# The first expert product with the weight block stationary and the tokens moving

### What does this kernel compute?

```python
# D = 256, H = 1024, E = 8 experts, K = 2 of them for each token
w, idx = jax.lax.top_k(probs, K)
wdense = jnp.sum(jax.nn.one_hot(idx, E, dtype=w.dtype) * w[..., None], axis=-2)
h = jax.nn.silu(jnp.einsum('btd,edf->betf', xn, W1))
y = jnp.einsum('betf,efd->betd', h, W2)
out = jnp.einsum('bte,betd->btd', wdense, y)
return out + res
```

### What was edited?

The first product's operands change places. Before, a block of 128 tokens was stationary and 512 columns of weights moved, so that the hidden values came out with tokens on the partitions, and after SiLU eight transposes turned them. Now a 128x128 block of weights is stationary and 128 tokens move, in 48 matmuls instead of 12, and the hidden values come out turned already. SiLU goes from two PSUM banks into two others, and ScalarE's copy to 16 bits and VectorE's split follow in the same step instead of the next one. The two halves of the hidden values have three buffers instead of one.

```diff
@@ -120,10 +120,9 @@
         xf = view(768, D).rearrange("p (k t) -> p k t", k=KD)
         xh = view(1024, 3 * D // 2, F16).rearrange("p (s k t) -> p s k t", s=3, k=KD)
         xl = view(1408, 3 * D // 2, F16).rearrange("p (s k t) -> p s k t", s=3, k=KD)
-        hs = view(1792, H)
-        hh = view(2816, H // 2, F16)
-        hl = view(3328, H // 2, F16)
-        ys = view(3840, 3 * D).rearrange("p (s d) -> p s d", s=3)
+        hh = view(1792, 3 * H // 2, F16).rearrange("p (s h) -> p s h", s=3)
+        hl = view(3328, 3 * H // 2, F16).rearrange("p (s h) -> p s h", s=3)
+        ys = view(4864, 3 * D).rearrange("p (s d) -> p s d", s=3)
 
         ident = sb("ident", [P, P])
         before = sb("before", [P, P], BF16)
@@ -516,19 +515,19 @@
             act.activation(top[:], top[:], ACT.Exp, scale=1.0 / TEMP).then_inc(w_exped, 1)
 
 
-            def upper_hidden(j):
-                for half in range(2):
-                    part = slice(512 * half, 512 * half + 512)
-                    act.wait_ge(hT_ready, j * 2 + (half + 1))
-                    act.activation(hh[:, part], ps[:, 2 + half], ACT.Copy, scale=H_SCALE).then_inc(hh_made, 1)
-
             def step(j, s, turn):
-                if not isinstance(j, int) or j > 0:
-                    upper_hidden(j - 1)
                 for half in range(2):
                     act.wait_ge(h_ready, j * 2 + (half + 1))
-                    act.activation(hs[:, 512 * half:512 * half + 512], ps[:, half], ACT.Silu,
+                    if not isinstance(j, int) or j > 0:
+                        act.wait_ge(split_done, j * 2 + (half - 1))
+                    act.activation(ps[:, 2 + half], ps[:, half], ACT.Silu,
                                    scale=1.0 / (W_SCALE * X_SCALE)).then_inc(silu_done, 1)
+                for half in range(2):
+                    act.wait_ge(silu_done, j * 2 + (half + 1))
+                    if not isinstance(j, int) or j > 2:
+                        act.wait_ge(y_ready, j - 2)
+                    act.activation(hh[:, s, 512 * half:512 * half + 512], ps[:, 2 + half], ACT.Copy,
+                                   scale=H_SCALE).then_inc(hh_made, 1)
                 for n in late(LATE_UPPER, j + 1):
                     upper(n)
@@ -541,7 +540,7 @@
                 upper(n)
 
             def finish(n):
-                upper_hidden(n - 1)
+                pass
 
             run_tiles(act, mybir.EngineType.Activation, step, finish)
@@ -766,21 +765,19 @@
                 dve.wait_ge(weighed[s], turn * 16 + 16)
                 dve.tensor_scalar(ys[:, s], ps[:, 7, 0:D], slot_w[:, s:s + 1], None, ALU.mult).then_inc(y_out, 1)
 
-            def lower_hidden(j):
+            def lower_hidden(j, s):
 
                 for half in range(2):
                     part = slice(512 * half, 512 * half + 512)
                     dve.wait_ge(hh_made, j * 2 + (half + 1))
-                    dve.scalar_tensor_tensor(out=hl[:, part], in0=ps[:, 2 + half], scalar=H_SCALE, in1=hh[:, part],
+                    dve.scalar_tensor_tensor(out=hl[:, s, part], in0=ps[:, 2 + half], scalar=H_SCALE, in1=hh[:, s, part],
                                              op0=ALU.mult, op1=ALU.subtract).then_inc(split_done, 1)
 
             def step(j, s, turn):
                 if not isinstance(j, int) or j > 1:
                     evacuate(j - 2, (s + 1) % 3, turn - (s < 2))
-                if not isinstance(j, int) or j > 0:
-                    lower_hidden(j - 1)
-
                 prepare(j + 1, (s + 1) % 3)
+                lower_hidden(j, s)
                 for n in late(LATE_LOWER, j):
                     lower(n)
@@ -788,7 +785,6 @@
 
             def finish(n):
                 evacuate(n - 2, (n - 2) % 3, (n - 2) // 3)
-                lower_hidden(n - 1)
                 evacuate(n - 1, (n - 1) % 3, (n - 1) // 3)
 
             run_tiles(dve, mybir.EngineType.DVE, step, finish)
@@ -954,25 +950,19 @@
                 pe.wait_ge(x_ready, j + 1)
                 if j_of(j) is not None:
                     pe.wait_ge(w_lo_made, 2 * min(j_of(j), E - 1) + 2)
-                for half in range(2):
-                    o = ps[:, half]
+                for c in range(HC):
+                    if c % 4 == 0 and (j_of(j) is None or j > 0):
+                        pe.wait_ge(silu_done, j * 2 + (c // 4 - 1))
+                    o = ps[:, c // 4, (c % 4) * P:(c % 4 + 1) * P]
                     for k in range(KD):
-                        part = bass.ds(at + (k * H + half * 512), 512)
-                        pe.matmul(o, xh[:, s, k], w_hi[:, part], start=(k == 0), stop=False)
-                        pe.matmul(o, xh[:, s, k], w_lo[:, part], start=False, stop=False)
-                        ins = pe.matmul(o, xl[:, s, k], w_hi[:, part], start=False, stop=(k == KD - 1))
-                    ins.then_inc(h_ready, 1)
-
-            def turn_hidden(j):
-
-                for c in range(HC):
-                    if c % 4 == 0:
-                        pe.wait_ge(silu_done, j * 2 + (c // 4 + 1))
-                    ins = pe.transpose(ps[:, 2 + c // 4, (c % 4) * P:(c % 4 + 1) * P], hs[:, c * P:(c + 1) * P], ident[:])
+                        part = bass.ds(at + (k * H + c * P), P)
+                        pe.matmul(o, w_hi[:, part], xh[:, s, k], start=(k == 0), stop=False)
+                        pe.matmul(o, w_hi[:, part], xl[:, s, k], start=False, stop=False)
+                        ins = pe.matmul(o, w_lo[:, part], xh[:, s, k], start=False, stop=(k == KD - 1))
                     if c % 4 == 3:
-                        ins.then_inc(hT_ready, 1)
-
-            def back(j, at):
+                        ins.then_inc(h_ready, 1)
+
+            def back(j, s, at):
 
                 pe.wait_ge(split_done, j * 2 + 2)
                 if not isinstance(j, int) or j > 0:
@@ -980,7 +970,7 @@
                 o = ps[:, 7, 0:D]
                 for c in range(HC):
                     part = bass.ds(at + (CHUNK + c * D), D)
-                    hi, lo = hh[:, c * P:(c + 1) * P], hl[:, c * P:(c + 1) * P]
+                    hi, lo = hh[:, s, c * P:(c + 1) * P], hl[:, s, c * P:(c + 1) * P]
                     pe.matmul(o, hi, w_hi[:, part], start=(c == 0), stop=False)
                     pe.matmul(o, hi, w_lo[:, part], start=False, stop=False)
                     ins = pe.matmul(o, lo, w_hi[:, part], start=False, stop=(c == HC - 1))
@@ -998,8 +988,6 @@
 
             def step(j, s, turn):
                 turn_rows(j + 1, (s + 1) % 3, turn + (s == 2))
-                if j_of(j) != 0:
-                    turn_hidden(j - 1)
                 if j_of(j) is None and s == PEELED % 3:
                     pe.wait_ge(w_lo_made, NW)
                 if (j_of(j) is None and s == PEELED % 3) or (j_of(j) is not None and j > PEELED):
@@ -1007,7 +995,7 @@
                 at = place(j)
                 hidden(j, s, at)
                 if j_of(j) != 0:
-                    back(j - 1, known["last"])
+                    back(j - 1, (s + 2) % 3, known["last"])
                 known["last"] = at
 
             keep_warm(WARM[3], 0)
@@ -1016,8 +1004,7 @@
             keep_warm(WARM[5], 0)
 
             def finish(n):
-                turn_hidden(n - 1)
-                back(n - 1, place(n - 1))
+                back(n - 1, (n - 1) % 3, place(n - 1))
 
             run_tiles(pe, mybir.EngineType.PE, step, finish)
```

More of the change, by code:

```diff
@@ L203, in gated_attention_moe @@
         uT_ready, xf_made, xh_made, x_ready = sem("uT_ready"), sem("xf_made"), sem("xh_made"), sem("x_ready")
-        h_ready, silu_done, hT_ready = sem("h_ready"), sem("silu_done"), sem("hT_ready")
+        h_ready, silu_done = sem("h_ready"), sem("silu_done")
         hh_made, split_done = sem("hh_made"), sem("split_done")
```

### Where does the old version spend its time?

The page is one execution under the profiler, slowest core; times in us unless marked ns, Lnnn a source line. Parts: engine busy times, 40 slices in busy tenths (PEclk is TensorE's granted clock), DMA queues, the critical chain, the costliest instruction groups (busy, mean ns, idle before and its releaser), DMA issues.

```text
span 377.9 us, 6798 instructions
## 1 busy us (share of the span) xinstructions
PE 317.8 (84%) x2116; PEld 226.0 (60%) x2117; DVE 212.9 (56%) x547; ACT 152.1 (40%) x246; POOL 162.2 (43%) x158
## 2 busy tenths in 40 slices
PE   7698998905659999998999999999999999999640
PEld 3576786503237666666766766676666666676430
DVE  2889876888758787634534445444453453544310
ACT  1476847660826563423324333233242332333200
POOL 4235220211243554545536446455454553644510
PEclk9999766855989999999999999999999999999865
DMA  7961627481175642221322213213222122222316
GB/s 239 390 224 49 223 104 265 126 320 69 43 215 162 180 121 36 42 43 28 42 42 38 34 39 42 42 28 44 39 35 49 28 42 42 36 38 38 45 11 225
DMA packets 22204, 36.46 MB, mean 96 GB/s; under 512 B 3495, under 2 KB 17485, under 8 KB 21805
## 3 DMA queue, kind: packets, MB, share of 16 engines
q1 hardware_dynamic: 12176, 21.76, 17.6%
q0 software_dynamic: 8544, 9.99, 16.0%
q10 hardware_dynamic: 1469, 4.51, 3.1%
HBM read 27.06 MB, written 11.29 MB: 101 GB/s over the span
## 4 chain that ended last, share of the span: by engine, by line
PE 45%; DMA 20%; POOL 13%; DVE 9%; issue 7%; ACT 2%; SPq 0%; DVEq 0%; POOLq 0%
DMA arena<-u_rows,src 16%; POOL z_rows L376 7%; PE ps L971 5%; PE ps L961 5%; PE ps L986 4%; POOL slot_w L361 4%; PE ps L984 4%; PE ps L962 4%; PE ps L985 4%; PE ps L963 4%; DMA z_rows<-arena,dst 2%; PE ps L862 2%; DVE arena L767 2%; PE ps L949 2%; DVE arena L713 2%
## 5 line engine op out<-in xcount | busy, mean ns | idle before, releaser
L376 POOL DMA_INDIRECT z_rows<-arena,dst x37 | 59.9, 1618 | 102.4 <-DVE arena L767 102.4
L523 ACT ACTIVATE arena<-ps 128x512 f16<-128x512 f32 x74 | 40.4, 594 | 112.6 <-PE ps L971 112.6
L984 PE MATMUL ps<-w_hi,arena 128*128 x296 | 81.6, 276 | 1.5 <-DVE arena L774 1.5
L985 PE MATMUL ps<-w_lo,arena 128*128 x296 | 81.6, 276 | 0.0
L986 PE MATMUL ps<-w_hi,arena 128*128 x296 | 81.5, 275 | 0.0
L774 DVE SCALAR_TENSOR_TENSOR arena<-ps,arena 128x512 f16<-128x512 f32 x74 | 47.9, 686 | 49.2 <-ACT arena L523 49.2
L530 ACT ACTIVATE arena<-ps 128x512 f32<-128x512 f32 x74 | 44.1, 597 | 50.0 <-PE ps L963 41.6
L767 DVE TENSOR_SCALAR arena<-ps,slot_w 128x256 f32<-128x256 f32 x37 | 17.9, 484 | 77.9 <-PE ps L986 77.6
L961 PE MATMUL ps<-w_hi,arena 128*128 x148 | 56.4, 381 | 0.4 <-issue 0.4
L962 PE MATMUL ps<-w_lo,arena 128*128 x148 | 56.3, 381 | 0.0
L963 PE MATMUL ps<-w_hi,arena 128*128 x148 | 56.2, 380 | 0.0
(11 more groups left out here) (168 smaller groups left out, 346.8 us busy)
## 6 DMA issues: line engine op xcount, KB each, us to landing
stage<-in_L_ffn_W SPq DMA_DIRECT2D x16, 1024.0 KB
xs<-in_x SPq DMA_DIRECT2D x4, 512.0 KB, 7.4
u_rows<-arena ACTq DMA_DIRECT2D x4, 512.0 KB, 4.7
z_rows<-xs ACTq DMA_DIRECT2D x1, 2048.0 KB, 6.3
out<-z_rows SPq DMA_DIRECT2D x2, 1024.0 KB, 6.7
arena<-u_rows,src POOLq DMA_INDIRECT x39, 2.8
slot_w<-w_rows,pair POOLq DMA_INDIRECT x39
z_rows<-arena,dst POOLq DMA_INDIRECT x37
```

The source lines that it names most:

```text
L376: pool.indirect_dma_start(out=z_rows, out_offset=bass.IndirectOffsetOnAxis(ap=dst[:, j:j + 1], axis=0), in_=ys[:, j % 3], in_offset=None, ...
L523: act.activation(hh[:, part], ps[:, 2 + half], ACT.Copy, scale=H_SCALE).then_inc(hh_made, 1)
L984: pe.matmul(o, hi, w_hi[:, part], start=(c == 0), stop=False)
L985: pe.matmul(o, hi, w_lo[:, part], start=False, stop=False)
```

### How fast was the old version?

| what | value |
|---|---|
| time, median of 3 runs | 383.33 us (380.57 to 384.62) |
| the profiled execution: time, span | 379.69 us, 377.9 us |
| TensorE matmul, weight load busy (share of span) | 317.8 us (84%), 226.0 us (60%) |
| VectorE, ScalarE, GpSimd busy | 212.9 us (56%), 152.1 us (40%), 162.2 us (43%) |
| chain that ended last: TensorE, DMA, GpSimd, VectorE, issue | 45%, 20%, 13%, 9%, 7% |
| mean granted TensorE clock | 0.923 of 2.4 GHz |
| mean of one: weight load of 128x128 f16 (L984), SiLU (L530), copy to f16 (L523), split (L774) | 99, 597, 594, 686 ns |
| mean of one: scatter (L376), weight fetch (L361), row fetch (L349) on GpSimd | 1618, 985, 998 ns |

### Did it help?

The edit cost 6.6% of the run time.

The changed kernel takes 404.74 us against 382.23 us of the kernel before (medians of 10 runs each): it is slower by 22.5 us. The ratio is 1.0657, with a 95% interval from 1.0596 to 1.0718; it compares only the faster runs of each kernel, as some runs of either are some per cent longer at a lower granted clock.

A forecast was written before the change was run, and what follows sets the result against it. TensorE and row transfers together bound the loop, 6.77 us a tile. Gains of 7 to 13 us there and 3.5 us in the tail, less 5 us early and perhaps 0.1 us a steady step, gave 373 us; forecast 374, range 364 to 390.

The forecast's parts named there:

- 48 matmuls of 128 columns take 2.6 to 3.0 us: TensorE's first product: 2.6 us by scaling the old rate by columns, 3.0 us at the pace of eight short matmuls.
- The eight transposes save 0.87 us a step: TensorE's step in the loop: dropping the eight transposes of the hidden values saves 0.87 us a step.
- Only half of a step's saving reaches the end: Loop of tiles: a step saves 0.5 to 0.87 us, a tile only 0.25 to 0.43 us.
- The first steps: First seven steps: the split ahead of late weight splits delays each evacuation some 2 us, costing about 5 us in all.
- The tail: After the loop: the last tile's transposes no longer hold up the second product, saving about 3.5 us.
- The strongest way to slower: First product: weight loads of 0.1 us don't hide, 48 take 4.8 us, about 400 us; slower by over 1%: 0.20.
- The sum: Whole kernel: gains in loop and tail less losses in first and steady steps, put at -10 us, 373 us.

### Why was the prediction wrong?

The main cause: TensorE's instruction stream, not its array, sets the pace of the changed first product. Its weights lie at an address that depends on the tile's expert, and every three matmuls are preceded and interrupted by register instructions that work out two addresses. Twelve matmuls of 512 columns hid eight of them in a step; 48 matmuls of 128 columns come with 32, and three matmuls then take 0.24 us where the array needs 0.17 us. The profile has the two register instructions of each three, at 0.05 and 0.03 us, and the weight load behind the first of them starts late. Over 28 steps of the loop, 7.49 us each in place of 6.83 us, this is 18.5 of the 24.2 us by which a profiled execution of 402.1 us is longer than the 377.9 us before. Two runs show it from both sides. With the addresses fixed in the program and all else kept (every tile then takes expert 0's first matrix), the first product fell from 4.1 to 2.7 us and the kernel from 404.7 to 392.3 us. The old kernel, tokens stationary and transposes in place, with only its first product cut into 48 addressed matmuls, took 401.6 us, with 7.49 us a step in the loop, the very step of the changed kernel.

- **"48 matmuls of 128 columns take 2.6 to 3.0 us" is the step that failed.** They took 4.1 us up to the start of the second product, where the old form took 2.6 us. The prediction scaled the old rate by columns and checked it against eight short matmuls of 78 columns, 0.06 us apart, from another stage. Those read at fixed addresses, and at a granted clock of 0.50, so the row couldn't show the arithmetic. The prediction gave the address arithmetic no place in the sum. The array's own figure was right: with fixed addresses each matmul took 0.055 us. The Trainium skill says on the page "TensorE: Matmul & The Clock Gate", section "Back-to-back issue gap", that sustained pairs of load and matmul come about 81 ns apart at 128 columns, and that the gap of an isolated matmul is about 56 ns. The changed kernel's 0.24 us for three agrees with the first figure, but the fixed addresses, with the same fresh load for each matmul, gave 0.055 us: in this kernel the slower pace is not the loads' doing.
- **"The eight transposes save 0.87 us a step" was true of the array and worth nothing here.** Once the sequencer is the limit, the array's transposes only let it get ahead: the old kernel with 48 matmuls and transposes and the changed kernel without them both run at 7.49 us a step. What TensorE gained, 0.54 us from the start of the row transposes to the first product, was more than taken back by 1.51 us in the product.
- **"Only half of a step's saving reaches the end" held for a gain and not for a loss.** Before, the loop of row transfers and TensorE shared the bound and TensorE waited 0.29 us a step for rows. A longer step uses up that wait, and the rest of the growth counts whole: the step grew by about 1 us, the tile by 0.66 us. With fixed addresses and the split back in the next step the wait for rows came back (36.0 us in all): TensorE's part of a step was 0.44 us shorter than in the kernel before, and a tile 0.18 us, somewhat under half.
- **The first steps** were put at 5 us lost, because VectorE's split of the hidden values now stands ahead of the late weight splits and makes the evacuation of the second product wait. Evacuations there did come 1.8 to 3.4 us after the product (0.04 to 0.24 us in the kernel before), but from the step of tile 0 to that of tile 8, early in the loop, the changed kernel took 68.8 us in place of 57.1 us: 11.7 us, over twice the estimate. The old kernel with a first product of 48 matmuls, its split where it had been, took 63.0 us, so about half of this comes with the longer first product. The split's place isn't shown as the cause of the rest. With the split alone put back the evacuations were on time, yet these steps took 69.0 us and the kernel 405.9 us, no less; with fixed addresses as well they took 67.4 us and the kernel 376.3 us, 8 and 16 us less than with fixed addresses alone. In that run a row fetch next to a 1 MB weight load took 6.9 us, and after such waits TensorE's granted clock was 0.53. How much of the first steps is such collisions stays open; no run took the weight loads out of the way.
- **The tail** gave 1.4 us, not 3.5: the last second product still started after 3.4 us of "issue", 3.2 us after the split that it needs had ended, as the transposes before had done after 2.7 us. What it waited for isn't shown.
- **The strongest way to slower** had the size, 400 us, but the wrong mechanism: it said that weight loads of 0.1 us don't hide behind short matmuls. They do, at 0.055 us each. That its 0.65 us a tile met the measured 0.66 us is luck: it halved a growth of 1.3 us a step, where the step grew by about 1 us and the tile lost two thirds of that.
- **The sum** was a little too good even by its own terms: a gain of 10 us in the loop (the middle of 7 to 13) and 3.5 us in the tail, less 5 us in the first steps, is 8.5 us, and with 0.1 us lost in each of 30 steady steps 5.5 us, not 10. Beside a miss of 30 us this is small. With the addresses fixed and the split put back, the time was 376.3 us, near the 374 us that were predicted, though its parts are not those of the prediction.

### What carries over to other kernels?

Before a product is cut into more and shorter matmuls, count the instructions that stand between them: with addresses in registers, each new address costs sequencer time, which matmuls of 512 columns hid here and matmuls of 128 columns did not. The idle time to look for is "issue" ahead of the first matmul of a group, with a weight load that starts late. A rate taken from matmuls at fixed addresses needn't hold for those at computed ones. Work taken off the array bought nothing while the sequencer was behind, and an estimate for a wait that two loops share has to be made separately for a gain and for a loss.

### What did the runs show of the hardware that was not expected?

Two register instructions for three matmuls of 128 columns cost 0.07 us for the three (0.24 against 0.17 us), while one, in a single run, costs nothing that shows (0.17 to 0.18 us): the limit appears at once, not in proportion. The sequencer can get ahead of the array by several matmuls: behind eight transposes the old kernel's first twelve short matmuls ran 0.055 us apart, and then the pace fell to 0.24 us for three. Fresh 128x128 blocks, whose loads are recorded as 0.10 us each, fed matmuls 0.055 us apart without loss when their addresses were fixed.
